# A conditioned linear-attention layer on one core: unit loop written out with an own order on each engine, projection moved to the bank of the transposed z

## The chip, the cores and the metric

The kernel runs on one core of one Trainium2 chip. The metric is device time in microseconds (us), the median of three runs. PE is TensorE's matrix product and PEld its weight load, DVE VectorE, ACT ScalarE, POOL GpSimd, SP the engine that issues most transfers.

## What is computed

Input x is 32 sequences x 64 tokens x 256 channels, float32, with 16 heads of 16 channels.

```
xn = layernorm(x, norm_scale, norm_bias)
q = xn @ Wq + bq;  k = xn @ Wk + bk;  v = xn @ Wv + bv
k = where(mask, -inf, k);  v = where(mask, 0, v)
q = softmax(q over the 16 channels of a head)
k = softmax(k over the 64 tokens of a sequence)
attn = einsum('bhse,bhsd->bhed', k, v);  y = einsum('bhtd,bhed->bhte', q, attn)
scale, shift = split(silu(cond) @ film_emb_W + film_emb_b)
h = layernorm(y, film_scale, film_bias) * (1 + scale) + shift
out = x + silu(h) @ film_out_W + film_out_b
```

## The kernel before

The 2048 tokens form 8 units of 256 tokens (4 sequences, 2 tiles of 128 tokens; TILES = 2, KD = 2 halves of the 256 channels). All float32 products are split into a high and a low part (z_hi, z_lo, w_hi, w_lo): three products (hi x hi, hi x lo, lo x hi) stand for one, so every high part needs an ACT copy and every low part a subtraction on DVE or POOL.

A unit u goes through these stages. DVE takes the statistics of x (L592, L598), POOL makes 1/sqrt(var) with a power, negates, forms the shift (scale_and_shift, L332) and normalises to z (L353). PE transposes z into the bank ps_z (z_transposed, L877); ACT copies z_hi, DVE subtracts z_lo. k_transposed (L934) makes the keys, channels on partitions, into ps_k, with a bias product L952 of 65 rows (kt_rows by tok_rows, which also carry the mask). DVE takes the maximum, ACT eight exponentials with sums (L518), POOL multiplies by the reciprocal (k_soft, L384). qv (L916) makes q and v of one tile in 512 columns of ps_qv, twelve products in two calls, with a bias product L929 of 33 rows (one_rows by b_rows, 256 columns). DVE's maximum and less_maximum treat one tile at a time. q_k_transposed (L956) transposes q and k into ps_t, ACT copies them to qk_t. a_blocks (L1027) makes 64x64 blocks k^T v into ps_yo, a_masked (L693) adds v's bias and masks by head, y_products (L1048) multiplies by q in ps_yo. DVE divides (y_of), takes statistics, POOL makes scale and shift, ACT normalises (yn), y_transposed (L990) transposes, film_factor (DVE), film_shift (POOL), silu_tanh (ACT) and silu (DVE, L712) follow, then silu_high (ACT), silu_low (POOL, h_lo, L393). projection (L974) multiplies by the output weights into ps_yo, POOL's bias_residual (L400) has added the bias to x, DVE's residual (L674) adds the product, SP stores.

The order is one list per engine, step(s): in step s an engine does the early stages of unit s, the middle ones of unit s - 1 (a), the statistics and FiLM of unit s - 2 (h) and the projection of unit s - 3 (o). Steps 1 to 3 are written out, steps 4 and 5 are one pass of a hardware loop, step 6 is written out, and a tail handles the last unit, with FiLM and projection of the last two units by channel half (y_halves, film_halves, silu_halves, projection_halves). On PE a step is:

```
k_transposed(s); q_k_transposed(a); z_transposed(s.back(-1))
wait(pe, y_read, h.times(G, G)); projection(o, ps_yo[:, :, 0:D])
qv(s, 0); y_transposed(h, h_t, a)
a_blocks(a, ps_yo); qv(s, 1); y_products(a)
```

In the head the biases of q and k are formed on the chip (norm_bias times the weights, plus the bias vector), and vectors of 256 numbers are loaded as rows and transposed on PE.

## Time and profile before

| | us |
|---|---|
| three runs | 112.32, 112.41, 112.84 |
| median | 112.41 |
| the profiled execution | 112.54 |
| its span, first to last instruction | 110.7 |
| PE busy in it | 94.3 |
| DVE, POOL, ACT busy | 86.4, 70.7, 65.0 |
| PE busy before 92 us, and from 92 us on | 83.1, 11.1 |
| last store issued, end of span | 108.1, 110.7 |

The span is the length of the trace. A busy time is the sum of an engine's instructions, so an engine can have a high share in one stretch and a low one in another. Matrix products overlap in their pipeline, so the distance between their starts tells more than their length. "issue" names time in which an engine waited for nothing that the profile shows.

### The profile page before, as it was taken

The page shows a single profiled execution, that of the slowest core. Times are in us where ns is not written, and L with a number is a line of the kernel's source. Part 1 is how long each engine was busy: PE and PEld are TensorE (multiplying, and loading weights), DVE is VectorE, ACT ScalarE, POOL GpSimd, SP SyncE. Part 2 cuts the span into 40 slices and gives each one's busy share as a digit, 9 for nine tenths or more (in the row PEclk, how much of TensorE's full clock was granted, in tenths as well). Part 3 has the DMA queues.
Part 4 walks back from the last instruction along what each step waited for, and adds up shares of the span by engine and source line. Part 5 has one row for each costly group of instructions (what it writes and reads, how often), then busy time and mean ns, then how long its engine had stood idle before and what let it go on. Part 6 is the DMA issues. An engine that isn't in the chain of part 4 may idle for free.

```text
span 110.7 us, 2906 instructions
## 1 busy us (share of the span) xinstructions
PE 94.3 (85%) x1015; PEld 73.6 (66%) x1015; DVE 86.4 (78%) x219; ACT 65.0 (59%) x224; POOL 70.7 (64%) x128
## 2 busy tenths in 40 slices
PE   0069999999999996999999999999999979629760
PEld 0014967996795695669866976698669657529550
DVE  5566987468688699779987997699569766979990
ACT  5065464668269646785587558664958696243520
POOL 4080478828745977796869587958095759984500
PEclk9999999999999999999999999999999999976999
DMA  2888956300000000020011002000200000002025
GB/s 57 273 257 262 342 192 191 99 0 3 3 0 6 3 0 6 25 70 0 6 48 46 0 0 84 17 6 6 95 0 0 6 0 0 6 0 95 0 95 189
DMA packets 6497, 6.89 MB, mean 62 GB/s; under 512 B 452, under 2 KB 5940, under 8 KB 6484
## 3 DMA queue, kind: packets, MB, share of 16 engines
q1 hardware_dynamic: 6308, 6.57, 18.6%
q10 hardware_dynamic: 176, 0.14, 0.5%
q8 instruction: 8, 0.13, 0.4%
q14 instruction: 5, 0.04, 0.1%
HBM read 4.61 MB, written 2.10 MB: 61 GB/s over the span
## 4 chain that ended last, share of the span: by engine, by line
DVE 31%; PE 30%; POOL 17%; issue 10%; ACT 6%; DMA 3%; POOLq 0%; DVEq 0%
PE ps_qv L930 13%; DVE bn L592 5%; DVE h L712 4%; POOL rstd L340 3%; DVE y L733 3%; DMA x_all<-x 3%; POOL z L353 3%; PE ps_qv L929 3%; ACT yn L507 2%; DVE k_max L668 2%; POOL h_lo L393 2%; PE ps_yo L1042 2%; POOL x_all L400 2%; PE ps_yo L986 2%; ACT k_exp L518 2%
## 5 line engine op out<-in xcount | busy, mean ns | idle before, releaser
L518 ACT ACTIVATE k_exp<-ps_k,k_max 128x64 f32<-128x64 f32 x64 | 19.0, 320 | 3.3 <-DVE k_max L668 3.3
L655 DVE TENSOR_REDUCE q_max<-ps_qv 128x16 f32<-128x256 f32 x16 | 6.8, 425 | 10.9 <-PE ps_qv L930 10.9
L930 PE MATMUL ps_qv<-w_hi,z_lo 128*128 128x512 f32 x32 | 14.3, 447 | 0.0
L518 ACT ACTIVATION_READ_ACCUMULATOR k_exp<-ps_k,k_max 128x1 f32 x64 | 13.7, 214 | 0.0
L930 PE MATMUL ps_qv<-w_hi,z_hi 128*128 128x512 f32 x32 | 13.6, 424 | 0.0
L930 PE MATMUL ps_qv<-w_lo,z_hi 128*128 128x512 f32 x32 | 12.6, 393 | 0.0
L340 POOL TENSOR_TENSOR rstd<-var_e,power 128x2 f32<-128x2 f32 x16 | 11.4, 712 | 1.3
L507 ACT ACTIVATE yn<-y,shift,rstd 128x256 f32<-128x256 f32 x14 | 7.7, 599 | 7.8 <-POOL shift L345 7.8
L393 POOL TENSOR_TENSOR h_lo<-h,h_hi 128x512 fp32r<-128x512 f32 x6 | 7.7, 1283 | 6.5 <-ACT h_hi L536 6.5
L400 POOL TENSOR_TENSOR x_all<-x_all,o_bias 128x512 f32<-128x512 f32 x8 | 10.7, 1345 | 0.0
L499 ACT ACTIVATE qk_t<-ps_t 128x512 f32<-128x512 f32 x16 | 8.7, 593 | 3.4 <-PE ps_t L967 3.3
L946 PE MATMUL ps_k<-z_hi,w_hi 128*128 128x256 f32 x32 | 10.2, 318 | 0.0
L337 POOL TENSOR_SCALAR var_e<-mv 128x2 f32<-128x2 f32 x16 | 3.9, 246 | 9.1 <-DVE mv L598 8.1
L384 POOL TENSOR_TENSOR k_soft<-k_exp,k_rec 128x512 f32<-128x512 f32 x8 | 8.4, 1047 | 2.1 <-DVE k_rec L691 2.1
L353 POOL TENSOR_SCALAR z<-x_all,rstd,shift 128x256 f32<-128x256 f32 x16 | 8.9, 566 | 0.9
L946 PE MATMUL ps_k<-z_lo,w_hi 128*128 128x256 f32 x32 | 9.3, 289 | 0.0
L946 PE MATMUL ps_k<-z_hi,w_lo 128*128 128x256 f32 x32 | 9.2, 288 | 0.0
L712 DVE SCALAR_TENSOR_TENSOR h<-th,hp 128x512 f32<-128x512 f32 x6 | 8.8, 1469 | 0.0
L374 POOL TENSOR_TENSOR hp<-h_scaled,film_s 128x512 f32<-128x512 f32 x6 | 6.3, 1045 | 3.0 <-DVE h_scaled L682 3.0
L530 ACT ACTIVATE q_exp<-q_sub 128x512 f32<-128x512 f32 x8 | 5.1, 635 | 5.2 <-DVE q_sub L660 5.2
L930 PEld LDWEIGHTS ps_qv<-w_hi,z_lo 128*128 128x128 f32 x32 | 6.0, 187 | 2.7
L536 ACT ACTIVATE h_hi<-h 128x512 fp32r<-128x512 f32 x6 | 3.8, 631 | 6.4 <-DVE h L712 6.4
...
## 6 DMA issues: line engine op xcount, KB each, us to landing
...
```

What stands on the lines that cost most here:

```text
L340: nc.gpsimd.tensor_tensor(scale[u.side][:], var[u.side][:], power[:], ALU.pow).then_inc(scale_done, 1)
L353: last = nc.gpsimd.tensor_scalar(z[u.side][:, j], x_tile(u, j), rstd[u.side][:, j:j + 1], shift[u.side][:, j:j + 1], ALU.mult, ALU.add)
L384: nc.gpsimd.tensor_tensor(k_soft[u.side][:].rearrange("p k (b t) -> p (k b) t", t=T), k_exp[u.side][:].rearrange("p k (b t) -> p (k b) t", ...
L393: nc.gpsimd.tensor_tensor(h_lo[u.side][:], h2[u.side][:], h_hi[u.side][:].bitcast(F32), ALU.subtract).then_inc(hlo_done, 1)
L400: nc.gpsimd.tensor_tensor(x_of(u), x_of(u), o_bias[:, None, :].to_broadcast([P, TILES, D]), ALU.add).then_inc(r_biased, 1)
L499: nc.scalar.activation(qk_t[u.side][:, j].rearrange("p a k t -> p (a k t)"), ps_t[:, j], ACT.Copy).then_inc(t_read, 1)
L507: last = nc.scalar.activation(yn[u.side][:, j], y[u.side][:, j], ACT.Identity, bias=shift2[u.side][:, j:j + 1], scale=rstd2[u.side][:, j:j ...
L518: last = nc.scalar.activation(k_exp[u.side][:, k, b * T:(b + 1) * T], ps_k[:, n * T:(n + 1) * T], ACT.Exp, bias=k_max[u.side][:, n:n + 1], ...
L655: nc.vector.tensor_reduce(q_max[u.side][:, j], q_of(j), X, ALU.max).then_inc(qmax_done, 1)
L712: nc.vector.scalar_tensor_tensor(h2[u.side][:].rearrange("p k t -> p (k t)"), th[u.side][:].rearrange("p k t -> p (k t)"), 1.0, hp[u.side] ...
L930: last = nc.tensor.matmul(ps_qv[:, j], a[u.side][:, k, t], w[:, k, 0:2 * D], start=k == 0 and n == 0, stop=end)
L946: nc.tensor.matmul(dst, w[:, k, ch], a[u.side][:, k], start=k == 0 and n == 0, stop=False)
```

## The change

- The class Unit, the step functions and the hardware loop go. Each engine has a straight list of calls with constant unit numbers, in an order of its own.
- The bias rows: b_rows now has 65 rows for q and k both, formed by three products in ps_yo (norm_bias times weights, and a product of 1 row with b_raw), one ACT copy (bias_high) and one DVE subtraction (bias_low). qv multiplies tok_rows (65 rows) by b_rows instead of one_rows (33) by b_rows.
- The host lays six vectors out as columns, so their transposes on PE and copies go. x of unit 0 is loaded in two tiles on two queues; cols, mask, const and b_raw are issued from ACT. SP's order is changed.
- z of unit 0 is made by DVE (z_first); for x POOL has two small steps instead of four, with (x - mean) * rstd. The low part of v's weights goes from POOL to DVE.
- DVE's maximum and less_maximum treat both tiles in one instruction.
- y_transposed writes one bank (ps_t[:, 1]) instead of half of each of two. The projection goes into ps_z instead of ps_yo and stands behind qv; z_transposed of the following unit waits for its residual.
- The last unit goes tile by tile from a_blocks on (functions last_*), and is stored in two tiles. Units 5 and 6 are no longer handled by halves.

```diff
-        b_rows = sb("b_rows", [ROWS, 2 * D], F32R)
-        one_rows = sb("one_rows", [ROWS, P], F32R)
-        kt_rows = sb("kt_rows", [65, D], F32R)
-        tok_rows = sb("tok_rows", [65, B * T], F32R)
+        b_rows = sb("b_rows", [WIDE, 2 * D], F32R)
+        tok_rows = sb("tok_rows", [WIDE, B * T], F32R)
...
-                            nc.tensor.matmul(ps_qv[:, j, 0:D], one_rows[:], b_rows[:, 0:D], start=False, stop=False)
+                            nc.tensor.matmul(ps_qv[:, j, 0:D], tok_rows[:, u * UT + j * P:u * UT + (j + 1) * P],
+                                             b_rows[:, 0:D], start=False, stop=False)
...
+            sp.dma_start(x_all[:, 0, 0], x_u[:, 0, 0]).then_inc(x_in[0], 16)
...
+            load_x(3)
             sp.dma_start(w_raw[:, :, O0:O0 + D], out_w.rearrange("(k p) n -> p k n", p=P)).then_inc(s_wo, 16)
             sp.dma_start(o_bias[:], out_b.rearrange("(a n) -> a n", a=1).to_broadcast([P, D])).then_inc(s_ob, 16)
...
+            def z_first():
+                dve.wait_ge(rstd_x, 1)
+                for j in range(TILES):
+                    done = nc.vector.tensor_scalar(z[0][:, j], x_all[:, 0, j], mv[0][:, j, 0:1], rstd[0][:, j:j + 1],
+                                                   ALU.subtract, ALU.mult)
+                done.then_inc(z_done, 1)
...
+            def maximum(u):
+                s = u % 2
+                dve.wait_ge(qv_full, TILES * (u + 1))
+                wait(dve, qsub_done, u - 1)
+                nc.vector.tensor_reduce(q_max[s][:], q_of(), X, ALU.max).then_inc(qmax_done, 1)
...
+            def bias_low():
+                dve.wait_ge(s_bhi, 1)
+                nc.vector.tensor_tensor(b_rows[32:33, :], ps_yo[32:33, 1, :], b_rows[32:33, :].bitcast(F32),
+                                        ALU.subtract).then_inc(s_blo, 1)
...
+            def bias_k():
+                pe.wait_ge(s_nwide, 1)
+                pe.wait_ge(s_wk, 16)
+                for k in range(KD):
+                    nc.tensor.matmul(ps_yo[0:ROWS, 1, D:2 * D], n_wide[:, k], w_raw[:, k, K0:K0 + D],
+                                     start=k == 0, stop=False)
+                pe.wait_ge(s_pick, 3)
+                pe.wait_ge(s_brow, 16)
+                nc.tensor.matmul(ps_yo[0:ROWS, 1, D:2 * D], b_pick[:], b_raw[:, D:2 * D], start=False, stop=True)
...
+            def last_masked(j, banks):
+                dve.wait_ge(l_a, j + 1)
+                dve.wait_ge(y_full, LAST - 1)
+                for k in range(KD):
+                    done = nc.vector.scalar_tensor_tensor(
+                        a_diag[last][:, k, :, j, 0:BLOCK],
+                        banks[:, :, (k * TILES + j) * BLOCK:(k * TILES + j + 1) * BLOCK], v_bias[:, k:k + 1],
+                        head_mask[:, None, 0:BLOCK].to_broadcast([P, TB, BLOCK]), ALU.add, ALU.mult)
+                done.then_inc(l_adone, 1)
...
+            def last_silu(j):
+                dve.wait_ge(l_tanh, j + 1)
+                dve.wait_ge(hlo_done, LAST - 1)
+                nc.vector.scalar_tensor_tensor(h2[last][:, :, tile_cols(j)], th[last][:, :, tile_cols(j)], 1.0,
+                                               hp[last][:, :, tile_cols(j)], ALU.add, ALU.mult).then_inc(l_silu, 1)
...
+            pe.wait_ge(zlo_done, 6)
+            projection(2, ps_z)
+            pe.wait_ge(y_read, 8)
+            a_blocks(4)
+            pe.wait_ge(t_read, 10)
+            y_transposed(3)
+            pe.wait_ge(res_done, 3)
+            z_transposed(6)
```

Before the change the calls of a middle stage are those of step(s) above. After it, on PE, they are, for unit 5: z_transposed(5), q_k_transposed(4, 0), y_products(3), q_k_transposed(4, 1), k_transposed(5), qv(5, 0), qv(5, 1), projection(2), a_blocks(4), y_transposed(3), z_transposed(6). On DVE: k_maximum(5), y_stats(3), the statistics of x of unit 7, maximum(5), k_reciprocal(5), less_maximum(5), residual(2), a_masked(4), film_factor(3), z_low(6), q_reciprocal(4), y_of(4), silu(3). In the rows that follow L946, L930, L986 are the products of keys, q/v and projection before, L1056, L1080, L1159 and L1164 after.

PE in a middle stage, before: from q_k_transposed to the first product of qv.

```order
L967 MATMUL ps_t<-const,k_soft 128x128 x2
L882 MATMUL ps_z<-const,z 128x128 x4
L986 MATMUL ps_yo<-w_hi,h_hi 128x256 x2
L986 MATMUL ps_yo<-w_lo,h_hi 128x256 x2
L986 MATMUL ps_yo<-w_hi,h_lo 128x256 x2
L986 MATMUL ps_yo<-w_hi,h_hi 128x256 x2
L986 MATMUL ps_yo<-w_lo,h_hi 128x256 x2
L986 MATMUL ps_yo<-w_hi,h_lo 128x256 x2
L930 MATMUL ps_qv<-w_hi,z_hi 128x512
```

PE in a middle stage, after: from the bias product of qv's second call to q_k_transposed of the next stage.

```order
L1078 MATMUL ps_qv<-b_rows,tok_rows 128x256
L1080 MATMUL ps_qv<-w_hi,z_lo 128x512
L1159 MATMUL ps_z<-w_hi,h_hi 128x256 x2
L1159 MATMUL ps_z<-w_lo,h_hi 128x256 x2
L1164 MATMUL ps_z<-w_hi,h_lo 128x256 x2
L1159 MATMUL ps_z<-w_hi,h_hi 128x256 x2
L1159 MATMUL ps_z<-w_lo,h_hi 128x256 x2
L1164 MATMUL ps_z<-w_hi,h_lo 128x256 x2
L1102 MATMUL ps_yo<-qk_t,v 64x64 x16
L1146 MATMUL ps_t<-const,yn 128x128 x4
L1040 MATMUL ps_z<-const,z 128x128 x4
L1089 MATMUL ps_t<-const,q_exp 128x128 x2
```

The projection moved from in front of qv to behind it, from ps_yo to ps_z, and z_transposed from in front of the projection to behind it.

PE in the head, before.

```order
L892 MATMUL ps_t<-const,norm_rows 128x4
L896 MATMUL ps_yo<-w_raw,nb_wide 33x256 x2
L882 MATMUL ps_z<-const,z 128x128 x4
L902 MATMUL ps_yo<-w_raw,nb_wide 33x256 x2
L946 MATMUL ps_k<-z_hi,w_hi 128x256
```

PE in the head, after.

```order
L992 MATMUL ps_yo<-w_raw,n_wide 33x256 x2
L996 MATMUL ps_yo<-b_raw,b_pick 33x256
L1040 MATMUL ps_z<-const,z 128x128 x4
L1001 MATMUL ps_yo<-w_raw,n_wide 33x256 x2
L1003 MATMUL ps_yo<-b_raw,b_pick 33x256
L1010 MATMUL ps_yo<-cols,w_raw 128x1 x4
L1040 MATMUL ps_z<-const,z 128x128 x4
L1056 MATMUL ps_k<-z_hi,w_hi 128x256 x2
```

Each bias has one product more, v's bias and the second z_transposed stand ahead of the first keys.

DVE at the end, before (the digit behind a name is the buffer: 0 unit 6, 1 unit 7).

```order
L712 SCALAR_TENSOR_TENSOR h21<-th1,hp1 128x512
L724 RECIPROCAL q_rec1<-ps_yo 128x32
L733 TENSOR_TENSOR y1<-ps_yo,q_rec1 128x4x64 x2
L592 BN_STATS bn21<-y1 128x6 x2
L598 BN_AGGR mv21<-bn21 128x2 x2
L674 TENSOR_TENSOR x_all<-ps_z,x_all 128x512
L757 TENSOR_TENSOR h_scaled0<-ps_t,film_g 128x256 x2
L757 TENSOR_TENSOR hp0<-h_scaled0,film_s 128x256 x2
L750 TENSOR_SCALAR yn1<-y1,mv21,rstd21 128x256 x2
L771 SCALAR_TENSOR_TENSOR h20<-th0,hp0 128x256 x2
L757 TENSOR_TENSOR h_scaled1<-ps_t,film_g 128x256 x2
L757 TENSOR_TENSOR hp1<-h_scaled1,film_s 128x256 x2
```

DVE at the end, after.

```order
L813 TENSOR_TENSOR hp1<-h_scaled1,film_s 128x2x128
L807 TENSOR_SCALAR yn1<-y1,mv21,rstd21 128x256
L767 TENSOR_TENSOR x_all<-ps_z,x_all 128x512
L813 TENSOR_TENSOR h_scaled1<-ps_t,film_g 128x2x128
L828 SCALAR_TENSOR_TENSOR h21<-th1,hp1 128x2x128
L813 TENSOR_TENSOR hp1<-h_scaled1,film_s 128x2x128
L834 TENSOR_TENSOR h_lo1<-h21,h_hi1 128x2x128
L828 SCALAR_TENSOR_TENSOR h21<-th1,hp1 128x2x128
L767 TENSOR_TENSOR x_all<-ps_z,x_all 128x512
L834 TENSOR_TENSOR h_lo1<-h21,h_hi1 128x2x128
L840 TENSOR_TENSOR x_all<-ps_k,x_all 128x256
L840 TENSOR_TENSOR x_all<-ps_z,x_all 128x256
```

The steps of one channel half of two units became steps of one tile of the last unit, with the whole residuals of units 5 and 6 among them.

## Rows read from the trace of the kernel before

**Rows 1.** The page: busy time, share of the span and instructions of each engine.
```profile
PE 94.3 (85%) x1015; PEld 73.6 (66%) x1015; DVE 86.4 (78%) x219; ACT 65.0 (59%) x224; POOL 70.7 (64%) x128
```

**Rows 2.** Busy time by stretch: PE, PEld, DVE, ACT, POOL, clock, DMA.
```profile
50.20:61.00 10.80, 10.57 (x125) 8.49 (x121) 9.39 (x24) 7.37 (x26) 8.29 (x15) 1.00 0.08 26
92.00:100.00 8.00, 4.69 (x115) 4.18 (x114) 6.24 (x20) 3.27 (x6) 7.50 (x11) 0.90 0.03 8
```

**Rows 3.** Timeline of PE, one middle stage: start us, us, instruction.
```profile
50.19 0.39 PE L946 MATMUL ps_k<-z_hi,w_hi 128*128 128x256 f32 x1
...
51.00 0.28 PE L952 MATMUL ps_k<-tok_rows,kt_rows 65*128 65x256 f32 x1
51.12 0.28 PE L946 MATMUL ps_k<-z_hi,w_hi 128*128 128x256 f32 x1
...
55.90 0.40 PE L930 MATMUL ps_qv<-w_hi,z_hi 128*128 128x512 f32 x1
56.13 0.39 PE L930 MATMUL ps_qv<-w_lo,z_hi 128*128 128x512 f32 x1
56.46 0.38 PE L929 MATMUL ps_qv<-b_rows,one_rows 33*128 33x256 f32 x1
56.77 0.50 PE L930 MATMUL ps_qv<-w_hi,z_lo 128*128 128x512 f32 x1
57.10 0.60 PE L997 MATMUL ps_t<-const,yn 128*128 128x128 f32 x4
57.63 0.69 PE L1042 MATMUL ps_yo<-qk_t,v 64*64 64x64 f32 x32
...
60.98 0.39 PE L946 MATMUL ps_k<-z_hi,w_hi 128*128 128x256 f32 x1
```

**Rows 4.** Waits: in total us, times, longest us.
```profile
PEld ps_qv L929 <- issue: 5.4, 15, 0.4
...
PE ps_yo L986 <- POOL h_lo L393: 0.9, 4, 0.2
...
PE ps_yo L986 <- DVE y L733: 0.6, 1, 0.6
```

**Rows 5.** Timeline of PE in the head.
```profile
5.60 1.89 PE L896 MATMUL ps_yo<-w_raw,nb_wide 128*33 128x256 f32 x4 [0.96 <-DMA w_raw<-L_cond_Wk]
8.40 1.11 PE L882 MATMUL ps_z<-const,z 128*128 128x128 f32 x4 [0.91 <-POOL z L353]
...
13.81 0.40 PE L930 MATMUL ps_qv<-w_hi,z_hi 128*128 128x512 f32 x1
```

**Rows 6.** DMA issues by line: KB each, us from issue to landing.
```profile
o_bias<-L_cond_film_out_b SPq DMA_DIRECT2D x1, 128.0 KB, 6.5
```

**Rows 7.** Timeline, silu on DVE beside POOL and alone.
```profile
50.23 1.30 POOL L400 TENSOR_TENSOR x_all<-x_all,o_bias 128x512 f32<-128x512 f32 x1
...
50.46 1.61 DVE L712 SCALAR_TENSOR_TENSOR h<-th,hp 128x512 f32<-128x512 f32 x1
...
95.59 0.68 DVE L712 SCALAR_TENSOR_TENSOR h<-th,hp 128x512 f32<-128x512 f32 x1
```

**Rows 8.** Timeline of the tail: first masked block, transposes, last residual.
```profile
93.93 0.87 DVE L700 SCALAR_TENSOR_TENSOR a_diag<-ps_qv,v_bias,const 128x256 f32<-128x256 f32 x2
...
99.02 1.09 PE L1008 MATMUL ps_t<-const,yn 128*128 128x128 f32 x4 [3.10 <-ACT yn L507]
...
107.41 0.69 DVE L674 TENSOR_TENSOR x_all<-ps_yo,x_all 128x512 f32<-128x512 f32 x1
```

**Rows 9.** Groups by form: busy us, mean ns | idle before.
```profile
L353 POOL TENSOR_SCALAR z<-x_all,rstd,shift 128x256 f32<-128x256 f32 x16 | 8.9, 566 | 0.9
...
L655 DVE TENSOR_REDUCE q_max<-ps_qv 128x16 f32<-128x256 f32 x16 | 6.8, 425 | 10.9 <-PE ps_qv L930 10.9
...
L668 DVE TENSOR_REDUCE k_max<-ps_k 128x8 f32<-128x512 f32 x8 | 5.4, 680 | 1.4 <-PE ps_k L952 1.3
...
L771 DVE SCALAR_TENSOR_TENSOR h<-th,hp 128x256 f32<-128x256 f32 x4 | 1.6, 418 | 0.1
```

More of the change, by code:

```diff
@@ L594, in mean_variance @@
[L594 to L605 removed]
+                    dve.wait_ge(x_late if u == 0 and j == 1 else x_in[u], 16)
@@ new lines, in _ @@
+            a_masked(0)
+            k_maximum(2)
+            q_reciprocal(0)
+            mean_of_x(5)
+            y_of(0)
+            y_stats(0)
+            z_low(3)
+            a_masked(1)
+            maximum(2)
+            less_maximum(2)
+            k_reciprocal(2)
+            film_factor(0)
+            q_reciprocal(1)
+            y_of(1)
+            y_stats(1)
+            silu(0)
+            k_maximum(3)
+            maximum(3)
+            less_maximum(3)
+            a_masked(2)
@@ new lines, in _ @@
+            residual(0, by_tile(ps_z))
+            k_reciprocal(3)
+            film_factor(1)
+            q_reciprocal(2)
+            z_low(4)
+            y_of(2)
+            y_stats(2)
+            silu(1)
+            k_maximum(4)
+            stats_of_x(6)
+            mean_of_x(6)
+            maximum(4)
+            less_maximum(4)
+            k_reciprocal(4)
+            residual(1, by_tile(ps_z))
+            a_masked(3)
+            film_factor(2)
+            z_low(5)
+            q_reciprocal(3)
@@ new lines, in _ @@
+            y_of(3)
+            silu(2)
+            k_maximum(5)
+            y_stats(3)
+            stats_of_x(7)
+            mean_of_x(7)
+            maximum(5)
+            k_reciprocal(5)
+            less_maximum(5)
+            residual(2, by_tile(ps_z))
+            a_masked(4)
+            film_factor(3)
+            z_low(6)
+            q_reciprocal(4)
+            y_of(4)
+            silu(3)
+            k_maximum(6)
+            y_stats(4)
+            maximum(6)
+            less_maximum(6)
@@ new lines, in _ @@
+            k_reciprocal(6)
+            residual(3, by_tile(ps_z))
+            a_masked(5)
+            film_factor(4)
+            z_low(7)
+            q_reciprocal(5)
+            y_of(5)
+            y_stats(5)
+            k_maximum(7)
+            silu(4)
+            a_masked(6)
+            k_reciprocal(7)
+            maximum(7)
+            less_maximum(7)
+            q_reciprocal(6)
+            film_factor(5)
+            y_of(6)
+            y_stats(6)
+            last_masked(0, ps_yo)
@@ new lines, in _ @@
+            silu(5)
+            last_masked(1, ps_qv)
+            last_reciprocal(0, ps_yo)
+            last_y(0, ps_yo)
+            last_stats(0)
+            last_reciprocal(1, ps_qv)
+            last_y(1, ps_qv)
+            film_factor(6)
+            last_normalised(0)
+            last_stats(1)
+            residual(4, by_tile(ps_z))
+            last_factor(0)
+            silu(6)
+            last_shift(0)
+            last_normalised(1)
+            residual(5, by_tile(ps_z))
+            last_factor(1)
@@ new lines, in _ @@
+            pe.wait_ge(zlo_done, 7)
+            projection(3, ps_z)
+            pe.wait_ge(y_read, 10)
+            a_blocks(5)
+            pe.wait_ge(t_read, 12)
+            y_transposed(4)
+            pe.wait_ge(res_done, 4)
+            z_transposed(7)
+            q_k_transposed(6, 0)
+            y_products(5)
+            pe.wait_ge(film_mul, 5)
+            q_k_transposed(6, 1)
+            pe.wait_ge(kexp_done, 7)
+            k_transposed(7)
+            pe.wait_ge(v_done, 13)
+            qv(7, 0)
```

1579 lines of the change are left out of this document (857 added, 722 removed).

## The prediction, made before the changed kernel was run

> **What bounds the kernel now.** I read the page's busy shares first: PE is busy for 85% of the span, and no other engine comes near it [rows 1]. A share is an average, so next the busy time by stage: in the stage of one unit in the middle of the run PE works 10.57 of 10.80 us and DVE 9.39, and between 92 and 100 us PE works only 4.69 of 8.00, at a granted clock of 0.90 [rows 2]. So there are two regimes: a long middle where PE alone sets the pace, and an end where short steps on DVE, ACT and POOL follow each other. Third the timeline of PE in that middle stage [rows 3]. One unit takes 60.98 - 50.19 = 10.79 us from its key product to the next one's. Inside it PE waits some 0.2 us for h_lo before the low part of the projection, 0.9 in four units [rows 4]. The rest looks full, but it isn't all work: the q/v products with 512 columns start 0.23 us apart (55.90 to 56.13), those with 256 columns 0.12 (51.00 to 51.12), yet around the bias product L929 the starts are 56.13, 56.46, 56.77, 57.10. That is 0.97 us where 0.23 + 0.12 + 0.23 = 0.58 would do, 0.39 too much. Fourth the waits: the weight load of L929 stands 5.4 us over 15 times in "issue", not in a semaphore [rows 4]. L929 contracts over 33 rows ("33*128"); L952, the bias product of the keys, contracts over 65 and follows its neighbour after the regular 0.12 [rows 3]. So it is the 33 rows that cost, not a bias product as such.
>
> **The change, part by part.**
>
> *Bias rows of q.* qv now multiplies 65 rows of tok_rows by 65 rows of b_rows, the form of L952. This is the largest term. Removed: 16 x 0.39 = 6.2 us of PE time. Bounds: nothing is gained if the pause belongs to the place and not to the 33 rows, 6.2 if all of it lies on the path. L952 is the nearest row and shows no pause. PE is the bound in units 1 to 6 (12 x 0.39 = 4.7 us in full); for the first and the last unit I count half (0.8). Taken: **-5.5**.
>
> The Trainium skill, TensorEngine Tiling (Array Packing), Tiling Modes, says that changing the tiling mode drains the engine, and gives the mode of 64 rows to contractions of up to 64. By it 65 rows stay in the mode of the neighbours and the 5.5 us are gained, as the pair L929 and L952 also suggests. Against it, TensorE: Matmul & The Clock Gate, LDWEIGHTS (loading the stationary operand), says that a load's time goes by its columns and not by its contraction rows; by that alone going from 33 to 65 changes nothing, which is the first rival below.
>
> *Projection behind qv, in ps_z.* h_lo of the unit gets the time of both qv calls (3.0 us) before PE asks for it, so the 0.9 us of four waits goes, and of the 0.6 that the first projection waited for y in ps_yo [rows 4] I count a third, since that unit is early: **-1.1** (-0.9 to -1.5). Added: z_transposed of the next unit now waits for the residual that empties ps_z. Cover: between the projection's end and that transposition PE has the a blocks (0.69) and y_transposed (0.53) [rows 3], some 1.2 us, and DVE needs 0.68 for the residual. Ahead of it on DVE stand maximum, k_reciprocal and less_maximum, two instructions of 512 columns at 0.68 each [rows 9] and a small one, started at the end of qv, about 1.5 us against 1.4 of projection (12 x 0.12). It just fits, so 0; if DVE is late by more than 0.5 us, PE waits for the rest. k_transposed wants z_hi and z_lo, 512 columns each, some 0.65 us one after the other; they lie under q_k_transposed (eight transposes, where four take 0.53: 57.10 to 57.63) and y_products (as long as the a blocks' 0.69 [rows 3]), 1.7 us: 0 again.
>
> *q's maximum and subtraction for both tiles at once.* 2 x 0.425 becomes about 0.68, twice [rows 9]: 0.34 us less DVE per unit. DVE isn't the bound in the middle, so 0 by itself; it pays for the tighter residual. But q_exp can start only after both tiles, later than before; k_soft and q_exp then end close to q_k_transposed. In units 2 and 3, where PE has no projection to cover them, I reckon **+0.4** of new waits (0 to 1.5).
>
> *silu beside bias_residual.* Before, h [rows 7] started at 50.46 while POOL's x_all ran from 50.23 to 51.53, and took 1.61 us; in the tail, with POOL idle, the same instruction took 0.68. In the new order silu stands elsewhere. It feeds ACT and POOL, which have slack in the middle: 0, but it makes DVE's 9.39 us of the stage some 8.4.
>
> *Head.* Gone are the transposition of norm_rows, its copies, the five small casts and sums of the bias rows, and POOL's negation and shift before the first z, whose two tiles DVE now does. First the gain: z(0) was ready just before 8.40 [rows 5]; by an estimate it is 1.7 us earlier, about 6.7: 0.8 for the two POOL steps with their hand-overs, 0.4 for two tiles at some 0.36 on DVE instead of 0.566 [rows 9], 0.5 for loads of one tile each. Then what eats it: bias_k now issues three products of 0.95 (L896: 1.89 for two [rows 5]) before z_transposed(0), so that one begins near 7.6, not 8.40. After it DVE has a chain that wasn't there: bias_low waits for bias_q, and weights_low(q) and weights_low(v) (POOL did v's before) stand behind it, so qv(0, 0) starts near 13.2 to 14.4 against 13.81 [rows 5]. From there PE goes through two qv in 3.0 us with nothing between. On POOL z_of(2) now stands behind two bias_residual calls, 1.3 us each [rows 7], that wait for o_bias, whose landing took 6.5 us [rows 6]. Eight issues earlier in SP's queue, so near 5.7 us by an estimate, it lands at 12.2 to 14; plus 2.6 and 1.1 (2 x 0.566 [rows 9]) gives z(2) at 16 to 18, when PE asks for it at about 16.6. Gain 0.8, new wait 0.5: **-0.3** (-2.0 to +1.0).
>
> *Tail.* From the first masked block of the last unit (93.93) to the end of the last residual (108.10) the kernel before needed 14.2 us, and PE stood still for 3.1 us of it [rows 8]. The same stretch of the new DVE queue, from row last_masked(0): masked blocks 0.9, silu 2 x 0.68, reciprocal, y and statistics of two tiles 2.4, film_factor(6) 0.68, two normalisations 0.7, residuals 3 x 0.68 + 2 x 0.42, eight tile steps of 256 columns at 0.38 = 3.1 (one took 0.418 on average [rows 9], and in a row they overlap a little): 12.0 us. DVE is then nearly never idle, so this sum is the length, if each partner answers in time. The other work of ACT and POOL for a tile lies beside the other tile. With 14.2 - 12.0 = 2.2, plus q_k_transposed(6) already done before k_transposed(7), less about 0.8 us of blocked or waiting starts, and the store of one tile instead of two: **-2.3** (0 to -3.5).
>
> *PE's clock.* In the tail the four transposes after the pause of 3.1 us took 1.09 us against 0.60 in the middle [rows 3, 8]: half speed, 1.2 instead of 2.4 GHz. The new tail has shorter pauses but more of them. No term; up to +0.8 in the third rival.
>
> The sum: 110.7 - 5.5 - 1.1 + 0.4 - 0.3 - 2.3 = 101.9 us of span. The profiled execution took 112.54, 1.84 more than its span, so 103.7; the median of the three runs was 0.1 lower than it: **103.6 us**.
>
> **The rivals.**
>
> 1. *The pause stays* (it hangs on the switch to a 256-column product inside an accumulation, not on 33 rows). For: nothing in the trace changes the rows alone. Against: L952 is such a product too, and has no pause. Time 103.6 + 5.5 = 109.1. Chance 0.08.
>
> 2. *The middle is set by the exchange between engines.* DVE has some 8.4 of 9.8 us of work and serves PE three times a unit in a fixed order; each late residual, q_exp or film_factor is a wait. Half a microsecond in six units: 106.6. For: DVE was at 9.39. Against: in the order above each need has 0.3 to 0.5 us in hand. Chance 0.12.
>
> 3. *The tail gains nothing.* Twelve more small DVE steps stand beside POOL's large ones, and h of 1.61 us [rows 7] shows what one meeting costs. The tail back at its old length (+2.3), half clock +0.8: 106.7. Chance 0.11. The Trainium skill, SBUF — State Buffer, SBUF: two separate sides, says that a DVE instruction with two SBUF inputs and a GpSimd instruction that reads SBUF exclude each other for a whole instruction. By it each of the last unit's shift, silu and low steps can be held up to 1.3 us; the pair of 1.61 and 0.68 us agrees.
>
> 4. *Slower than before, through ps_z.* PE, ACT and DVE hand one bank round: z_transposed 0.5, z_high and z_low some 0.65 each, projection 1.4 (12 x 0.12), residual 0.68, then the next z_transposed. Should the residual come late, the unit waits for all of it in order. It decides from 0.5 us of lateness on; to lose all 8.8 us the residual must be 2.3 us late in each of five units, so that each waits 1.8 us or more; with 1.9: 103.6 + 9.5 = 113.1. For: POOL may hold silu before it by 1.3 us. Against: DVE is then idle again before maximum; it had 1.4 us free even in the stage before [rows 2]. Chance 0.03.
>
> **How the numbers follow.** The forecast's own case (100.9 to 105) has 0.62; the rivals 0.08, 0.12, 0.11 and 0.03; below 100.9 0.03; about as before, because nothing works as counted, 0.01. All favourable ends together (-6.2, -1.5, 0, -2.0, -3.5) would give 99.3; they hardly come together, so I take two thirds of the way, 100.9. The high end takes in rivals 2 and 3: 107.2. Outside lie 0.15. A measurement of this kernel can tell about 0.5% (0.6 us) from no change; by that faster has 0.95, same 0.02, slower 0.03.
>
> **What would show it.** Right: no "issue" wait before the bias product of qv; key products of units 4 to 7 9.8 us apart; no wait of PE before the projection; last residual some 12 to 13 us after the first masked block. Wrong: starts 0.3 us apart around the bias product (rival 1); PE waiting for x_all before z_transposed (4) or for q_exp and k_soft (2); in the tail DVE instructions of 256 columns longer than 0.42 us, or PE transposes at half speed (3); PE waiting for z of unit 2 over 1 us (head).

## The result and the profile after

The changed kernel took 109.31 and 109.60 us against 112.5 before: a ratio of 0.973 (95% interval 0.968 to 0.977), 3.1 us faster. Forecast were 103.6 us, 100.9 to 107.2. The direction was right, but two thirds of the gain are missing. Ratios compare fast runs alone: two more runs of the changed kernel took 111.16 and 113.16 us at a lower granted clock (0.969 and 0.954 against 0.999), and the traces of b_65, am_33 and best_wt below are of slow runs.

The page after: busy time of the engines, and the granted clock in 40 slices of the 107.8 us.

```profile
PE 90.9 (84%) x1017; PEld 74.9 (69%) x1017; DVE 78.3 (73%) x202; ACT 65.0 (60%) x220; POOL 75.6 (70%) x110
...
PEclk9999999999999999999999999999999999999999
```

Against [rows 1] PE has 3.4 us less work, DVE 8.1 less, and POOL, which issues 18 instructions fewer, has 4.9 us **more** (70.7 to 75.6). Busy time by stage (columns as in [rows 2]): the stages of units 3 to 6, each from its own first key product to the next unit's, and the tail window of [rows 2].

```profile
37.38:51.49 14.11, 11.97 (x165) 10.23 (x164) 11.19 (x26) 9.77 (x32) 11.79 (x17) 1.00 0.06 20
51.49:60.92 9.43, 9.43 (x124) 8.47 (x122) 7.05 (x18) 7.32 (x26) 7.99 (x12) 1.00 0.09 30
60.92:71.52 10.60, 9.53 (x124) 8.49 (x122) 8.22 (x22) 7.93 (x27) 6.36 (x10) 1.00 0.08 27
71.52:82.22 10.70, 9.54 (x123) 8.51 (x122) 7.58 (x18) 6.71 (x24) 8.40 (x12) 1.00 0.08 27
92.00:100.00 8.00, 5.09 (x75) 4.18 (x76) 6.86 (x21) 2.80 (x5) 6.29 (x11) 1.00 0.03 10
```

Forecast were 9.8 us a unit with PE busy throughout. The stage of unit 4 is even better, 9.43 us and full. But in those of 5 and 6 PE stands still for 1.1 us each, and the one of unit 3 takes 14.11 us with PE at work for 11.97. The same stage of the kernel before:

```profile
38.50:50.19 11.69, 10.82 (x127) 8.47 (x121) 10.18 (x25) 7.56 (x27) 9.28 (x15) 1.00 0.07 24
```

These two do not hold the same work: the new order puts 38 more products into it (165 against 127) and fewer into the stage of unit 2. So one stage can be compared between versions with the new order, but between before and after only sums of stages. What PE waits for most behind the head (in total, times, longest) are results that went through POOL. It never waits for a residual before z_transposed, on which the fourth rival rested; the third line below is of projections in the tail.

```profile
PE ps_t L1146 <- ACT yn L446: 2.7, 3, 1.2
...
PE ps_t L1089 <- POOL k_soft L240: 1.9, 1, 1.9
...
PE ps_z L1159 <- DVE x_all L767: 1.1, 3, 0.7
```

Yet no single wait is large. The chain of waits points at the cause: between 42.6 and 78.5 us every piece of it is POOL or "issue". Up to 57 us POOL works without a break; later it stands still three times itself (1.0, 2.1 and 1.7 us), waiting for DVE and ACT. A stretch of the chain (start us, us, what):

```profile
45.82 2.47 POOL z L232 x2
48.30 0.65 POOL x_all L287
48.95 0.53 issue
49.48 1.05 POOL k_soft L240
50.53 1.00 POOL hp L270
51.53 1.25 POOL x_all L287
```

Here POOL does z of unit 5 for 2.47 us, then the bias for the residual, then k_soft, for which PE waits. z is also the costliest group of POOL (busy us, mean ns of one | idle before):

```profile
L232 POOL TENSOR_SCALAR z<-x_all,mv,rstd 128x256 f32<-128x256 f32 x14 | 17.8, 1278 | 0.2
```

A tile of 128x256 takes 1278 ns. Before it took 566 [rows 9]. The old form was x * rstd + shift (multiply, add); the new one is (x - mean) * rstd (subtract, multiply), which saves two small steps, 0.26 and 0.23 us, and adds 2 x 0.71 us a unit. My working counted the small steps as gone and put the new tiles at 0.566.

### The profile page after: what moved, and what is told of

Its sections match the earlier page's. It is cut to its first block, busy times and chain, and to the rows that moved or that the text cites. A ratio compares the mean times of both kernels' runs of the same rounds, so it can differ in the third digit from the quotient of the medians.

```text
span 107.8 us, 2918 instructions
## 1 busy us (share of the span) xinstructions
PE 90.9 (84%) x1017; PEld 74.9 (69%) x1017; DVE 78.3 (73%) x202; ACT 65.0 (60%) x220; POOL 75.6 (70%) x110
## 4 chain that ended last, share of the span: by engine, by line
POOL 35%; PE 34%; issue 14%; DVE 7%; DMA 4%; ACT 2%; ACTq 2%; POOLq 0%; DVEq 0%
PE ps_qv L1080 9%; POOL z L232 7%; PE ps_k L1056 6%; POOL h_lo L280 6%; POOL rstd L252 4%; POOL x_all L287 4%; DMA b_raw<-bias_row 4%; POOL hp L270 4%; PE ps_z L1040 3%; POOL k_soft L240 3%; POOL neg_mean L249 2%; PE ps_z L1159 2%; PE ps_yo L1001 2%; PE ps_yo L1010 2%; DVE y L725 1%
## 5 line engine op out<-in xcount | busy, mean ns | idle before, releaser
L232 POOL TENSOR_SCALAR z<-x_all,mv,rstd 128x256 f32<-128x256 f32 x14 | 17.8, 1278 | 0.2
L1080 PE MATMUL ps_qv<-w_hi,z_hi 128*128 128x512 f32 x32 | 13.4, 419 | 0.0
L1080 PE MATMUL ps_qv<-w_lo,z_hi 128*128 128x512 f32 x32 | 12.8, 400 | 0.0
L1080 PE MATMUL ps_qv<-w_hi,z_lo 128*128 128x512 f32 x32 | 12.8, 400 | 0.0
L684 DVE TENSOR_REDUCE q_max<-ps_qv 128x32 f32<-128x512 f32 x8 | 5.5, 690 | 8.1 <-PE ps_qv L1080 8.1
L280 POOL TENSOR_TENSOR h_lo<-h,h_hi 128x512 fp32r<-128x512 f32 x7 | 9.0, 1285 | 3.4 <-ACT h_hi L460 3.4
L287 POOL TENSOR_TENSOR x_all<-x_all,o_bias 128x512 f32<-128x512 f32 x8 | 10.2, 1282 | 0.1
L1089 PE MATMUL ps_t<-const,q_exp 128*128 128x128 f32 x32 | 6.4, 283 | 3.0 <-POOL k_soft L240 1.9
L412 ACT ACTIVATE z_hi<-ps_z 128x512 fp32r<-128x512 f32 x8 | 4.8, 597 | 5.9 <-PE ps_z L1040 5.9
L223 POOL TENSOR_SCALAR var_e<-mv 128x2 f32<-128x2 f32 x8 | 1.9, 242 | 9.0 <-DVE mv L591 8.9
L668 DVE TENSOR_REDUCE k_max<-ps_k 128x8 f32<-128x512 f32 x8 | 5.5, 688 | 3.4 <-PE ps_k L1061 3.3
L454 ACT ACTIVATE th<-hp 128x512 f32<-128x512 f32 x7 | 4.4, 631 | 5.8 <-POOL hp L270 5.7
L1056 PE MATMUL ps_k<-z_hi,w_hi 128*128 128x256 f32 x32 | 7.5, 319 | 0.0
L1159 PE MATMUL ps_z<-w_hi,h_hi 128*128 128x256 f32 x30 | 6.5, 299 | 1.1 <-DVE x_all L767 1.1
L1080 PEld LDWEIGHTS ps_qv<-w_hi,z_lo 128*128 128x128 f32 x32 | 6.2, 193 | 1.5
L1080 PEld LDWEIGHTS ps_qv<-w_hi,z_hi 128*128 128x128 f32 x32 | 6.3, 198 | 1.1 <-issue 0.2
```

Of the source, the lines that this page charges most:

```text
L232: done = nc.gpsimd.tensor_scalar(z[s][:, j], x_all[:, u, j], mv[s][:, j, 0:1], rstd[s][:, j:j + 1], ALU.subtract, ALU.mult)
L280: nc.gpsimd.tensor_tensor(h_lo[s][:], h2[s][:], h_hi[s][:].bitcast(F32), ALU.subtract).then_inc(hlo_done, 1)
L287: nc.gpsimd.tensor_tensor(x_all[:, u], x_all[:, u], o_bias[:, None, :].to_broadcast([P, TILES, D]), ALU.add).then_inc(r_biased, 1)
L1056: nc.tensor.matmul(dst, w[:, k, ch], a[s][:, k], start=n == 0 and k == 0, stop=False)
L1080: done = nc.tensor.matmul(ps_qv[:, j], a[s][:, k, t], w[:, k, 0:2 * D], start=k == 0 and n == 0, stop=end)
L1089: nc.tensor.transpose(ps_t[:, j, k * P:(k + 1) * P], q_exp[s][:, j, k * P:(k + 1) * P], ident)
```

## The experiments

The table has one row for each kernel: the start of the first key product of units 0 and 1, then the time from each unit's to the next one's, then from unit 7's to the end of the span, us; last the ratio to the kernel before, run on the same chip. The times are of one trace each, the ratios of two to five runs.

| kernel | k(0) | k(1) | 1-2 | 2-3 | 3-4 | 4-5 | 5-6 | 6-7 | 7-end | ratio |
|---|---|---|---|---|---|---|---|---|---|---|
| before | 11.30 | 20.71 | 8.54 | 9.25 | 11.69 | 10.79 | 10.90 | 10.77 | 28.09 | 1 |
| b_65 | 11.73 | 20.86 | 7.80 | 8.87 | 11.65 | 9.85 | 10.54 | 10.77 | 29.67 | 0.979 |
| b_submul | 12.64 | 22.75 | 8.74 | 9.27 | 12.23 | 10.94 | 10.97 | 10.94 | 27.75 | 1.026 |
| after | 14.43 | 22.04 | 8.08 | 7.26 | 14.11 | 9.42 | 10.60 | 10.71 | 25.58 | 0.973 |
| a_33 | 13.97 | 21.89 | 8.86 | 8.02 | 14.10 | 10.20 | 10.60 | 10.69 | 26.35 | 0.998 |
| a_addmul | 14.07 | 20.67 | 8.06 | 7.25 | 13.02 | 9.37 | 9.38 | 10.18 | 26.40 | 0.941 |
| am_33 | 13.85 | 21.63 | 8.85 | 8.01 | 13.02 | 10.14 | 10.15 | 10.18 | 28.31 | 0.963 |
| am_best | 11.38 | 19.23 | 8.06 | 7.25 | 12.74 | 9.77 | 9.38 | 9.60 | 26.16 | 0.930 |

**The form of z.** Four kernels. a_fma is after with the old form:

```diff
+ neg_rstd = rstd * -1; shift = mean * neg_rstd      # two small POOL steps
- tensor_scalar(z[s][:, j], x_all[:, u, j], mv[s][:, j, 0:1], rstd[s][:, j:j+1], ALU.subtract, ALU.mult)
+ tensor_scalar(z[s][:, j], x_all[:, u, j], rstd[s][:, j:j+1], shift[s][:, j:j+1], ALU.mult, ALU.add)
```

> The kernel after with one thing put back: GpSimd makes z of units 1 to 7 as x*rstd + shift (multiply, add), as before, with the two small steps for shift; everything else, the order too, is that of after. Theory 1 (the new form of z, subtract then multiply, takes 1278 ns a tile against 566 ns and GpSimd sets the middle): 14 tiles at about 566 ns again, 10.0 us of GpSimd gone, some 3.2 us of small steps back (0.26 + 0.23 us, seven times), units in the middle under 9.9 us apart, time 103.5 to 107. Rival A (GpSimd is merely near the bound; TensorE, with its half-speed head and its exchange with ScalarE and VectorE, sets the end): z drops to 566 ns all the same but the time stays within 1 us of after, 108.5 to 110.5. Rival B (z is slow by where it stands, beside another engine's access, and not by its form): z stays at 1.2 to 1.3 us.

a_addmul is after with a sum first, and the negated mean from a small step:

```diff
+ neg_mean_x = mean * -1
- ..., mv[s][:, j, 0:1], rstd[s][:, j:j+1], ALU.subtract, ALU.mult)
+ ..., neg_mean_x[s][:, j:j+1], rstd[s][:, j:j+1], ALU.add, ALU.mult)
```

> The kernel after with z of GpSimd as (x + neg_mean)*rstd, add then multiply, neg_mean by one small step ahead of the deviation. It tells what makes the tile slow. If it is subtraction, or the mean read out of the pair of mean and variance: about 566 ns a tile and the time of the version with multiply and add or 0.5 us under it. If it is the order, a sum first and a product second: about 1.28 us a tile and the time of after, 109 to 111.

am_sub is a_addmul with `mean * 1` and `ALU.subtract`: the slow operations without the read from the pair in mv.

> The version with the mean copied into a tile of its own (times 1.0 instead of -1.0) and z as (x - mean)*rstd: subtract, then multiply, no pair of mean and variance read. If subtraction is what is slow on GpSimd in this form: 1.25 us a tile and a time of 109.5 to 111. If it was the reading of the mean out of the pair: 0.57 to 0.63 us a tile and 106.

b_submul is the kernel before with the new form (the statistics of x then wait for z, which now reads the mean, and no longer for shift):

```diff
- x_tile(u, j), rstd[u.side][:, j:j+1], shift[u.side][:, j:j+1], ALU.mult, ALU.add)
+ x_tile(u, j), mv[u.side][:, j, 0:1], rstd[u.side][:, j:j+1], ALU.subtract, ALU.mult)
```

> The kernel before with one thing of the change alone: z as (x - mean)*rstd on GpSimd (the small steps for shift stay, unused). Theory 1: 16 tiles at about 1278 ns, 11.4 us more on GpSimd, which was busy 61 us of 110.7 and has room for it in part: 112.5 to 116, and z is waited for in the chain. Rival B (slow by place): 16 tiles stay at about 566 ns and the time stays at 112.4.

Measured, z of POOL in the four (busy us, mean ns), in that order:

```profile
L240 POOL TENSOR_SCALAR z<-x_all,rstd,shift 128x256 f32<-128x256 f32 x14 | 8.5, 617 | 0.2
```

```profile
L236 POOL TENSOR_SCALAR z<-x_all,neg_mean_x,rstd 128x256 f32<-128x256 f32 x14 | 8.7, 626 | 0.2
```

```profile
L236 POOL TENSOR_SCALAR z<-x_all,neg_mean_x,rstd 128x256 f32<-128x256 f32 x14 | 17.6, 1264 | 0.2
```

```profile
L353 POOL TENSOR_SCALAR z<-x_all,mv,rstd 128x256 f32<-128x256 f32 x16 | 19.8, 1244 | 0.9
```

Add first or multiply first: 617 and 626 ns. Subtract first: 1278, 1264 and 1244 ns, in both kernels, whatever the mean is read from. So it is the subtraction, and neither the place, nor the order of sum and product, nor the operand. The times: a_fma 0.941 (0.935 to 0.947), a_addmul 0.941 (0.934 to 0.947), both some 106.0 us; am_sub, a single run, 111.07; b_submul 1.026 (1.020 to 1.032), slower than before.

By the ratios the form of z is worth 0.973 - 0.941 = 0.032 in after, 3.6 us. The traces give less. In a_addmul the stages 3-4, 5-6 and 6-7 are 1.1, 1.2 and 0.5 us shorter, the others the same to 0.06, and 7-end is 0.8 longer: from k(1) to the end **2.1 us** (83.65 against 85.77; a_fma 2.4, and am_sub 2.4 longer than a_addmul). The other 1.4 us lie ahead of k(1), where in neither trace PE waits for a z of POOL; am_mt below has the cheap z and k(1) at 22.00, as late as after. That part is at least mostly the moment at which PE comes to full speed, told under "The head". So z cost 2.1 to 3.6 us. The 10 us of POOL time came to that little since POOL has waits of its own. With the cheap z PE is full in the stages of units 4 and 5:

```profile
49.00:58.37 9.37, 9.37 (x124) 8.39 (x122) 7.62 (x21) 7.29 (x26) 8.20 (x14) 1.00 0.09 30
58.37:67.75 9.38, 9.38 (x124) 8.41 (x122) 8.35 (x22) 7.91 (x27) 4.87 (x8) 1.00 0.09 31
67.75:77.93 10.18, 9.42 (x124) 8.41 (x122) 7.48 (x18) 6.71 (x24) 7.76 (x13) 1.00 0.08 28
```

Alone in the kernel before the same form costs 2.9 us, 2.0 of them ahead of k(1): PE waits 2.38 us instead of 0.91 for z of unit 0, so k(0) is 1.3 us later, and it runs at half speed longer.

**The pause at 33 rows.** Three kernels. b_65 is before with 65 rows in the bias product of q:

```diff
- b_rows = sb("b_rows", [33, 2 * D], F32R); one_rows = sb("one_rows", [33, P], F32R)
+ b_rows = sb("b_rows", [65, 2 * D], F32R); one_rows = sb("one_rows", [65, P], F32R)
+ nc.vector.memset(b_rows, 0.0)                      # at the very start, ahead of the statistics of x
```

> The kernel before with one thing of the change alone: the product of the bias of q reads 65 rows (one_rows and b_rows widened with rows of zeros, a memset of b_rows on VectorE at the very start), all else as before. The prediction's largest term: 16 pauses of 0.39 us less 0.05 are gone, 5.5 us, so 106.5 to 108 if TensorE sets the middle. Rival (the pause is gone, yet VectorE or another engine takes the place of TensorE): the product's neighbours stand 0.12 us apart but the time falls by under 2 us, 110.5 to 112. Rival (pause not from the row count): the pauses stay, 112.4.

am_33 and a_33 are a_addmul and after with 33 rows put back:

```diff
- matmul(ps_qv[:, j, 0:D], tok_rows[:, ...], b_rows[:, 0:D], start=False, stop=False)
+ matmul(ps_qv[:, j, 0:D], tok_rows[0:33, ...], b_rows[0:33, 0:D], start=False, stop=False)
```

> The version with z as (x + neg_mean)*rstd, with the bias product of q put back to 33 rows (the first 33 of tok_rows and b_rows; rows 0 and 32 hold the bias, so the sum is the same). Theory (the pause goes with the row count, and TensorE sets this version's middle): 16 products with a pause of 0.3 to 0.4 us each; the 65 rows are worth 0.34 x 16 = 5.5 us where TensorE is the bound, and here 3 to 5.5 us, so 109 to 111.6 against 106.15. Rival (the pause falls into waits that are there anyway): under 2 us, 106.2 to 108.

> The kernel after itself (its slow z kept) with the bias product of q put back to 33 rows. If the pause is hidden where GpSimd sets the pace: in units 4 to 7 the key products stay about 10.2 us apart, and the time rises by 0 to 1.5 us over the 109.5 of after. If it counted in full wherever it stands: 0.34 x 16 = 5.5 us more, 115. From the 2.4 us that it was worth in two other versions: 110.5 to 112.

In after the pause is gone; a bias product (L1078) follows 0.23 us behind and is followed after 0.12:

```profile
75.70 0.39 PE L1080 MATMUL ps_qv<-w_lo,z_hi 128*128 128x512 f32 x1
75.93 0.28 PE L1078 MATMUL ps_qv<-b_rows,tok_rows 65*128 65x256 f32 x1
76.05 0.40 PE L1080 MATMUL ps_qv<-w_hi,z_lo 128*128 128x512 f32 x1
```

But by the ratios it was worth 2.4 us in before (0.979, 0.970 to 0.988, from two runs, which leaves its size unclear), 2.5 us in a_addmul (0.963 less 0.941) and 2.8 us in after (0.998 less 0.973), not 5.5; each time less than its theory and more than its rival had said, but for a_33, where the third case, 110.5 to 112, came nearest (111.7 to 113.4). The pair after and a_33 tells why, stage by stage: +0.77 (twice 0.385 us, as I had it) in 1-2, 2-3, 4-5 and 7-end, 3.1 us in all, and **nothing at all** in 3-4, 5-6 and 6-7, where the pause lies in time that PE would have waited anyway. With z made cheap (a_addmul and am_33) 5-6 joins the first kind, 3-4 and 6-7 still don't; that is 3.1 us before unit 7 alone, more than the 2.5 of the ratio. In the kernel before, b_65 is 0.74 and 0.94 us shorter in 1-2 and 4-5, 0.38 and 0.36 in 2-3 and 5-6, but only 0.04 and 0.00 in 3-4 and 6-7. The pause in those two was covered even before. The 7-end of b_65 and am_33 can't be used: their granted clock is 0.50 from 88.7 to 92.1 and from 98.9 to 102.4 us, and from 98.8 to 105.6 us. The Trainium skill, TensorEngine Tiling (Array Packing), Tiling Modes, says that a change of tiling mode drains the engine; that 33 rows pause and 65 don't agrees with it in all three pairs. The pause measured here is 0.385 us.

**The head.** am_head is a_addmul with another order there:

```diff
  PE:  bias_k, z_transposed(0), bias_q,
-      bias_v, z_transposed(1), k_transposed(0), qv(0, 0), qv(0, 1)
+      k_transposed(0), z_transposed(1), qv(0, 0), qv(0, 1), bias_v
  DVE: z_low(0),
-      bias_low, weights_low(0), weights_low(V0), ...
+      weights_low(0), weights_low(V0), bias_low, ...
```

> The version with z as (x + neg_mean)*rstd and another order in the head alone: TensorE does the key products of unit 0 ahead of the transposes of unit 1, and bias_v behind qv of unit 0; VectorE splits the weights of q and v ahead of bias_low; v_bias behind. Theory 1 (the head costs 1.3 to 2.6 us because bias_v, 1.80 us, and the transposes, 0.95 us, stand ahead of the key products): key products of unit 0 start at about 11.7 instead of 14.1, bound by bias_low at 13.4 for their end, and those of unit 1 come 1 to 1.5 us earlier; time 104.7 to 105.5. Rival (the head is paced by z of unit 1 and 2 on GpSimd or by ScalarE behind it): unit 1 starts at 20.7 as now and the time stays at 105.8 to 106.3.

It took 0.945 (0.942 to 0.949) against 0.941: no gain. Its k(0) is 2.2 us earlier, at 11.84, as Theory 1 had it, and its k(1) 1.0 us later, which neither had. Timeline of PE in after's head (start us, us, instruction):

```profile
11.96 1.87 PE L1010 MATMUL ps_yo<-cols,w_raw 128*128 128x1 f32 x8
13.69 1.09 PE L1040 MATMUL ps_z<-const,z 128*128 128x128 f32 x4
14.43 0.78 PE L1056 MATMUL ps_k<-z_hi,w_hi 128*128 128x256 f32 x2
...
17.99 0.63 PE L1080 MATMUL ps_qv<-w_lo,z_hi 128*128 128x512 f32 x1
...
18.84 0.40 PE L1080 MATMUL ps_qv<-w_hi,z_hi 128*128 128x512 f32 x1
...
22.04 0.48 PE L1056 MATMUL ps_k<-z_hi,w_hi 128*128 128x256 f32 x2
```

bias_v (L1010) takes 1.87 us for eight products, and products of 512 columns start 0.42 us apart up to 18.84, then 0.23: half speed, 1.2 instead of 2.4 GHz, for 14 us, though the granted clock of this stretch is 1.00. PE works from 5.02 us on with a single pause of 0.2 us. In before, full speed came at 12.9. When it comes differs from run to run: with after's head at 16.2 (a_addmul), 16.5 (a_fma), 16.9 (am_33), 18.8 (after), 19.3 (am_mt) and 20.0 us (am_sub); with before's head 12.9, 13.6 (b_65) and 15.4 (b_submul). In a_33 it came at about 11 us, but PE then waited 1.00 us for the slow z of unit 1 and fell back to half speed from 14.7 to 18 us, this time with a granted clock of 0.50. So the slow z costs time in the head too when PE is fast early:

```profile
11.53 1.05 PE L1010 MATMUL ps_yo<-cols,w_raw 128*128 128x1 f32 x8
13.58 0.63 PE L1040 MATMUL ps_z<-const,z 128*128 128x128 f32 x4 [1.00 <-POOL z L232]
...
15.50 0.63 PE L1056 MATMUL ps_k<-z_hi,w_lo 128*128 128x256 f32 x2
```

With am_head's order it was 17.6 and in best_wt 17.9, but in am_best, with the same head, 11:

```profile
11.84 0.80 PE L1060 MATMUL ps_k<-z_hi,w_hi 128*128 128x256 f32 x2
12.44 0.63 PE L1060 MATMUL ps_k<-z_hi,w_lo 128*128 128x256 f32 x2
...
21.63 0.49 PE L1060 MATMUL ps_k<-z_hi,w_hi 128*128 128x256 f32 x2
```

```profile
11.38 0.50 PE L1060 MATMUL ps_k<-z_hi,w_hi 128*128 128x256 f32 x2
11.72 0.40 PE L1060 MATMUL ps_k<-z_hi,w_lo 128*128 128x256 f32 x2
...
19.23 0.48 PE L1060 MATMUL ps_k<-z_hi,w_hi 128*128 128x256 f32 x2
```

k(1) follows that moment: 21.63 in am_head and 21.44 in best_wt against 19.23. Between kernels with the same code in the head it is worth 2 us, so what the head's order is worth these runs can't tell. Nor do they show what sets the moment.

am_best adds two edits of order to am_head, for POOL's and ACT's waits; am_mt has those two without the other head:

```diff
  ACT:  - y_normalised(1), k_exponential(3)          + k_exponential(3), y_normalised(1)
  POOL: - softmax_k(7), bias_residual(7), film_shift(5), silu_low(4), deviation_y(6), ..., silu_low(6)
        + softmax_k(7), silu_low(4), film_shift(5), deviation_y(6), ..., silu_low(6), bias_residual(7)
```

> The version before this one (z by add and multiply, other head) with two more edits of order: ScalarE does k_exponential(3) ahead of y_normalised(1), and GpSimd does silu_low(4) right behind softmax_k(7) and bias_residual(7) last. If the waits seen there (0.9 us of ScalarE for shift at 43.2, 0.7 us of GpSimd ahead of the deviation of unit 6) are on the path: 0.7 + 0.7 us under the version with the other head, 103.3 to 104.3. If the next wait stands right behind them: within 0.4 us of it.

> The version with z as (x + neg_mean)*rstd and the two edits of order in the middle (k_exponential(3) first) and the tail (silu_low(4) early, bias_residual(7) last), without the other head. If the other head is worth nothing, as its own run said (106.3 against 105.9 to 106.2): as good as the version with all three, 104 to 105.2. If the three only work together: 105.5 to 106.2.

am_best took 0.930 (0.925 to 0.936), median 105.1 us: the fastest kernel here, beating before and after. That lies between its two forecasts (103.3 to 104.3, or within 0.4 us of am_head's 106.4). am_mt took 0.947 (0.942 to 0.951), median 107.0: above both of its forecasts, and not faster than a_addmul. From k(1) to the end the traces give 83.6 us (a_addmul), 83.4 (am_mt), 83.0 (am_head), 83.0 (am_best): the two edits of order are worth 0.3 us without the other head and nothing with it. am_best's lead is its k(1) at 19.23. Its ratio rests on its three fastest runs; all five lie between 103.98 and 106.30 us, all five of am_head between 106.25 and 106.61. A lucky head of 2 us in some of its runs would look like this; whether its order makes the early moment likelier is open.

best_wt and best_wh add products without use to am_best, to see what PE's speed costs:

```diff
  best_wt:   y_transposed(6)
           + 4 x matmul(ps_k, w_hi[:, 0, 0:128], w_hi[:, 0, 0:512])
             last_transposed(0)
           + 2 x the same
             projection(5)
  best_wh: + 7 x matmul(ps_k, warm[:, 0:128], warm)  # bfloat16, ones, ahead of bias_k
```

> The version with all three edits of order, and products without use on TensorE in the two idle stretches of the tail at 89.9 and 91.4 us (four, then two, of 128x512, into a bank that is free), ahead of the transposes of the last unit's first tile and ahead of projection(5). In that version the products of 92.9 to 96.3 us stand 0.21 us apart and the granted clock of 90 to 96 us is 0.75. If the idle time brings the clock down: they stand 0.12 us apart, granted clock near 1.0, 0.8 to 1.5 us saved less at most 0.4 us for the added work, 103 to 104.4 median. If the clock falls for what the chip did before and not for the pause: no change or 0.2 to 0.6 us more.

> The version with all three edits of order, and seven products without use on TensorE (128x512, bfloat16, on a tile of ones) at 1.5 to 4.7 us, while it waits for the key weights. In all versions the products up to 13 to 19 us stand 0.21 us apart per 256 columns, half speed, though the granted clock shows 1.00. If TensorE reaches full speed some time after it begins to work: the bias products and transposes of 4.6 to 11 us run at full speed, 1.89 to about 0.95 us and so on, the key products of unit 0 start 2 to 3.5 us earlier unless z or the weights hold them, and 1 to 2.5 us are saved. If not, no change (104 to 106).

In a_addmul the products of the tail run at half speed after pauses of 1.1 and 0.7 us (granted clock 0.50 from 94.7 to 98.1); each of these rows is two products, 0.43 us for what takes 0.23:

```profile
94.61 0.73 PE L1163 MATMUL ps_z<-w_hi,h_hi 128*128 128x256 f32 x2 [0.70 <-DVE x_all L771]
95.14 0.63 PE L1163 MATMUL ps_z<-w_lo,h_hi 128*128 128x256 f32 x2
95.57 0.63 PE L1168 MATMUL ps_z<-w_hi,h_lo 128*128 128x256 f32 x2
```

In best_wt they don't:

```profile
92.42 1.19 PE L1193 MATMUL ps_k<-w_hi 128*128 128x512 f32 x4
...
94.91 0.51 PE L1163 MATMUL ps_z<-w_hi,h_hi 128*128 128x256 f32 x2 [0.24 <-DVE x_all L771]
95.26 0.39 PE L1163 MATMUL ps_z<-w_lo,h_hi 128*128 128x256 f32 x2
95.49 0.39 PE L1168 MATMUL ps_z<-w_hi,h_lo 128*128 128x256 f32 x2
```

Its five runs have a mean granted clock of 0.991 to 1.000, those of am_best 0.976 to 0.984, so the added products probably keep the speed up. The pauses alone don't bring it down each time: after has the same two, 1.10 and 0.70 us, and its granted clock stays at 1.00. The half speed is gone, but the tail isn't shorter: from k(7) to the end 26.04 us against 26.16 in am_best, and 0.932 (0.926 to 0.939) against 0.930. At this place the tail waits for DVE and the others, not for PE's speed. Later or longer half speed may well cost: am_33, with it from 98.8 to 105.6 us, has a 7-end of 28.31, where a_addmul's 26.40 and two pauses of 0.385 give 27.17. In best_wh PE was at full speed at once (L999: 1.02 us for what took 1.89), but at 7.80 and 8.84 at half speed again, and this time the granted clock fell too:

```profile
1.44 2.99 PE L1196 MATMUL ps_k<-warm 128*128 128x512 bf16 x7 [1.44 <-DVE warm L849]
5.07 1.02 PE L999 MATMUL ps_yo<-w_raw,n_wide 128*33 128x256 f32 x4 [0.64 <-DMA w_raw<-L_cond_Wk]
...
7.80 1.12 PE L1047 MATMUL ps_z<-const,z 128*128 128x128 f32 x4 [0.69 <-DVE z L603]
8.84 1.92 PE L1008 MATMUL ps_yo<-w_raw,n_wide 128*33 128x256 f32 x4
...
11.34 0.51 PE L1063 MATMUL ps_k<-z_hi,w_hi 128*128 128x256 f32 x2
...
13.30 0.39 PE L1068 MATMUL ps_k<-tok_rows,b_rows 65*128 65x256 f32 x1 [1.00 <-DVE b_rows L641]
...
19.55 0.48 PE L1063 MATMUL ps_k<-z_hi,w_hi 128*128 128x256 f32 x2
```

```profile
PEclk9995899999999999999999999999999999995899
```

And the key products of unit 0 wait 1.00 us for b_rows at 13.30, whose chain (bias_q on PE, a copy on ACT, a subtraction on DVE) sets the head once PE is fast. k(0), at 11.34, is no earlier than am_best's 11.38. Its six runs took 105.0 to 107.5 us, median 106.8 (the record gives a ratio of 0.950, 0.945 to 0.955; its two fastest runs alone would give 0.936): no gain over am_best; why the median is higher, the traces don't tell.

## Why the prediction was wrong

Point by point, by the terms of its sum.

- **POOL's z (no term of its own; +2.1 to +3.6 us).** The step that failed. The part on the head took the new tiles of POOL at "2 x 0.566 [rows 9]", the group of the old operations, and the negation and shift as gone. The row was of the same engine, shape and instruction name, but not of the same operations; none of before's rows on POOL had a subtraction by a scalar. It should have been an unknown with bounds, and POOL, at 70.7 us of work, named as the engine that it could make the bound.
- **Bias rows of q (-5.5; measured -2.8 by the ratios, -3.1 from k(1) on by the traces).** The second step that failed. Mechanism and size of one pause were right (0.385 us), the count was wrong: the units in which the pause lay on the path. "PE is the bound in units 1 to 6" was read from the window of one stage, that of unit 4 [rows 2], which indeed is of that kind. The stage before it is 11.69 us long and has PE at work for 10.82; that row would have shown that not all are. (Unit 6's stage has PE at work for 10.56 of 10.77 us, and there too the pause was covered, so the busy share alone doesn't tell.)
- **The other terms (-1.1 + 0.4 - 0.3 - 2.3 = -3.3; left over -2.2 to -3.7).** 109.6 = 112.54 - 2.8 + 3.6 - 3.7, or with 2.1 for z a remainder of -2.2. They are known only so: the projection behind qv and the last unit by tiles weren't tried alone. By the table, with the same pauses in both, 7-end gave -1.7 (a_33 against before; forecast -2.3), the stages from k(1) to k(7) gave -1.6 with the cheap z (am_33, 60.34 us against 61.95; forecast -0.7), and k(1) came 1.2 us later (a_33) instead of 0.3 earlier: the head's term had the wrong sign in these traces. PE works there almost without a wait, at half speed, for 6 us longer than before; the working had not considered that, and three products for each bias, v's bias and a second z_transposed stand in it. DVE's h beside POOL, 1.61 us in [rows 7], averages 0.71 in after (1.47 before), as said; that agrees with the rule of the Trainium skill that the third rival cites, in SBUF — State Buffer, SBUF: two separate sides.
- **The signs.** No "issue" before the bias product: seen. Units 4 to 7 9.8 us apart: not in after (9.42, 10.60, 10.71), but in a_addmul on average (9.37, 9.38, 10.18; mean 9.64), where the forecast middle came true for these units. From the first masked block to the end of the last residual 13.6 us, not 12 to 13. Of the signs of being wrong, PE waited 1.9 us for k_soft (rival 2's sign).
- **The rivals.** Rival 2 (the middle set by the exchange between engines) is what happened in kind, at 106.6 with a chance of 0.12; its engine was to be DVE with late residuals, but it was POOL. Rivals 1 and 4 did not happen. The half speed in the tail of rival 3 appears in several versions, not in after's trace, and costs about 0.1 us in am_best. A small slip: two thirds of the way from 103.6 to 99.3 is 100.7, not 100.9.

Both large errors, 2.7 and 2.1 to 3.6 us, lay in the same direction, and with them the sum gives 108.4 to 109.9. That it ends at the measured 109.6 is partly luck, as the other terms miss one by one. The range had held the ends of each priced term, but a part of the change that got no term had no ends.
